# Column sums of a count matrix: TensorE products with a marker column in place of VectorE additions

**Profiler page.** The page is one execution under the profiler, slowest core; times in us unless marked ns, Lnnn a source line. Parts: engine busy times, 40 slices in busy tenths (PEclk is TensorE's granted clock), DMA queues, the critical chain, the costliest instruction groups (busy, mean ns, idle before and its releaser), DMA issues. The chain is left out here.

```text
span 8155.3 us, 115186 instructions
## 1 busy us (share of the span) xinstructions
PE 5465.7 (67%) x24882; PEld 3639.9 (45%) x24883; DVE 4915.4 (60%) x12773; ACT 2339.4 (29%) x10229; POOL 5197.9 (64%) x5046
## 2 busy tenths in 40 slices
PE   2566621113639799456655656655599999999995
PEld 2566610001314444345554545544455555555553
DVE  3677871114528788888888888887544343334344
ACT  0000000000000200257766766767522222222225
POOL 4777777778860420477777777774077777777773
PEclk8777855556869899656666666666655555555555
DMA  9611101222326456233332333335022222222224
GB/s 354 200 8 7 8 5 22 23 37 92 123 72 196 155 192 204 55 81 82 79 79 75 79 78 76 79 79 69 12 57 55 55 55 55 55 55 55 55 55 39
DMA packets 679215, 654.89 MB, mean 80 GB/s; under 512 B 531005, under 2 KB 565018, under 8 KB 670554
## 3 DMA queue, kind: packets, MB, share of 16 engines
q0 software_dynamic: 160640, 230.49, 13.6%
q1 hardware_dynamic: 357758, 302.70, 13.1%
q10 hardware_dynamic: 160348, 116.45, 4.5%
HBM read 522.52 MB, written 126.66 MB: 80 GB/s over the span
## 5 line engine op out<-in xcount | busy, mean ns | idle before, releaser
L782 POOL DMA_INDIRECT big<-tab,big x1664 | 1687.2, 1014 | 1038.7 <-DMA big<-recd_dram 446.6
L796 POOL DMA_INDIRECT g<-tab,rec x1664 | 1573.4, 946 | 840.7 <-issue 466.7
L747 POOL DMA_INDIRECT atab<-x x1568 | 1708.4, 1090 | 595.0 <-issue 499.0
L929 ACT ACTIVATE msg<-big,g 128x32 f32<-128x32 f32 x6656 | 1494.7, 307 | 259.1 <-PE ps L1178 244.0
L1178 PE MATMUL ps<-msg,oh 128*128 128x136 f32 x3328 | 870.4, 405 | 454.4 <-DVE big L1677 352.2
L1826 DVE TENSOR_TENSOR oht<-ps,g 128x256 f32<-128x256 f32 x832 | 353.0, 424 | 1207.1 <-issue 457.0
L1244 PE MATMUL ps<-msg,oh 128*128 128x129 f32 x3328 | 1021.1, 462 | 35.7 <-DVE big L1503 35.5
L1244 PEld LDWEIGHTS ps<-msg,oh 128*128 128x128 f32 x3328 | 775.5, 323 | 577.2 <-ACT msg L969 279.4
L1234 PE MATMUL ps<-w31b,zt 16*128 16x256 f32 x1664 | 1012.8, 710 | 5.1 <-ACT zt L962 5.1
L1077 PE MATMUL ps<-big 128*128 128x512 bf16 (+1 forms) x3224 | 733.1, 380 | 364.7 <-DMA big<-atab 329.1
L1178 PEld LDWEIGHTS ps<-msg,oh 128*128 128x128 f32 x3328 | 673.8, 277 | 581.2 <-issue 329.3
(11 more groups left out here) (354 smaller groups left out, 7688.1 us busy)
## 6 DMA issues: line engine op xcount, KB each, us to landing
big<-atab SPq DMA_DIRECT2D x124, 800.0 KB, 4.8
atab<-big ACTq DMA_DIRECT2D x62, 1568.0 KB, 8.5
big<-atab SPq DMA_DIRECT2D x124, 768.0 KB, 4.6
xr<-drow SPq DMA_DIRECT2D x105, 512.0 KB
big<-tab,big POOLq DMA_INDIRECT x1664
g<-tab,rec POOLq DMA_INDIRECT x1664
atab<-x POOLq DMA_INDIRECT x1568
xr<-lin_dram ACTq DMA_DIRECT2D x832, 8.0 KB
```

The costliest lines, as they stand in the source:

```text
L747: gp.indirect_dma_start(out=atab1, out_offset=bass.IndirectOffsetOnAxis(ap=idxall[:, t:t + 1], axis=0), in_=cntall[:, t:t + 1], in_offset= ...
L782: gp.indirect_dma_start(out=rows[:, s, u, :], out_offset=None, in_=tab2, in_offset=bass.IndirectOffsetOnAxis(ap=recb[:, y, 2 * j + u, 0:1] ...
L796: gp.indirect_dma_start(out=g[:, s, u, 0:D], out_offset=None, in_=table, in_offset=bass.IndirectOffsetOnAxis(ap=rec[:, k, 2 * (q % 2) + u, ...
L929: sc.activation(msg[:, s % 2, u, h * C:h * C + C], rows[:, s, u, h * C:h * C + C], ACT.Copy, scale=wback[:, y, 0, u, j * H + h:j * H + h + 1])
```

**Starting point.**

| | before |
|---|---|
| time, median of 3 runs | 8139.75 us (8138.82 to 8147.05) |
| time of the profiled execution | 8157.13 us |
| its span | 8155.3 us |
| mean granted TensorE clock | 0.654 of full speed |
| busy: PE / DVE / ACT / POOL | 67% / 60% / 29% / 64% |
| POOL, count scatters (L747) | 1568, 113.4 to 2401.1 us |
| DVE, additions of windows in layer 0 (L1540) | 122 of 3425 ns (median), 1972.4 to 2679.5 us |

**Task.**

```python
def _L0_gnn_ref(x, x_clique, node2clique_index, W, b):
    gathered = x_clique[clique_idx]
    summed = jax.ops.segment_sum(gathered, node_idx, num_segments=n_nodes)
    count = jax.ops.segment_sum(jnp.ones((gathered.shape[0],), dtype=x_clique.dtype), node_idx, num_segments=n_nodes)
    mean = summed / jnp.maximum(count, 1.0)[:, None]
    out = mean @ W.T + b
    return out
...
x = _layernorm(x + _L0_gnn_ref(x, L0_gnn_x_clique, edge_index, L0_gnn_W, L0_gnn_b), axis=-1)
```

**Modification.** In the first half of layer 0 VectorE no longer adds the windows. Instead TensorE makes seven more products for each window, all into bank 7 of PSUM: the stationary matrix is seven columns wide, all zero but for a column of ones in place b, so that row b of the result gets the column sums of bank b. After the 62 windows VectorE copies these 7 x 512 sums to `cs`, and 25 small products turn them into columns. The buffers of this half wait for TensorE alone. The second half of layer 0, and layer 1, still use VectorE.

```diff
+BANKS = -(-HALF[0] // 512)
...
+        mark = dinv[:, 0:BANKS].bitcast(BF16)
...
                     if n >= AB:
                         sp.wait_ge(s_apass, n - AB + 1)
-                        sp.wait_ge(s_acol, n - AB + 1)
+                    if n - AB >= NX:
+                        sp.wait_ge(s_acol, n - AB + 2 - NX)
...
+            def columns_of_rows():
+                for w in range(HALF[0] // P):
+                    last = mm(ps[:, 7, w:w + 1], cs[0:BANKS, w % 4 * P:w % 4 * P + P], ident[0:BANKS, w // 4:w // 4 + 1],
+                              start=True, stop=True)
+                last.then_inc(s_deg, 1)
...
+                        if n < NX:
+                            for b in (0, 6, 1, 2, 3, 4, 5):
+                                last = mm(ps[0:BANKS, 7, 0:banks[b]], mark[:, BANKS - 1 - b:2 * BANKS - 1 - b],
+                                          abuf[:, n % AB, b * 512:b * 512 + banks[b]],
+                                          start=(w == b == 0), stop=(w == NX - 1 and b == 5))
                         last.then_inc(s_apass, 1)
...
                         if w == 0 and h:
-                            pe.wait_ge(s_acol, n)
-                            columns(0)
-                pe.wait_ge(s_acol, number(layer, 1, NX))
+                            pe.wait_ge(s_acol, n - NX + 1)
+                            if layer:
+                                columns(0)
+                            else:
+                                columns_of_rows()
+                pe.wait_ge(s_acol, number(layer, 1, NX) - NX + 1)
...
+            link(v.memset(mark[:, BANKS - 1:BANKS], 1.0))
...
             def columns(layer, weighted):
-                for h in range(2):
+                if layer == 0:
+                    dve.wait_ge(s_apass, NX)
+                    v.tensor_copy(cs[0:BANKS, 0:512], ps[0:BANKS, 7, :]).then_inc(s_acol, 1)
+                for h in range(1 - layer, 2):
...
-                        if n:
-                            dve.wait_ge(s_acol, n)
+                        dve.wait_ge(s_acol, n - NX + 1)
```

**After the run.** The edit saved 1.8% of the run time.

| | before | changed |
|---|---|---|
| time, median | 8141.63 us (8138.82 to 8147.05, 4 runs) | 7995.7 us (7994.81 to 7996.66, 4 runs) |
| span of the profiled execution | 8155.3 us | 7993.1 us |
| all count scatters on GpSimd: busy, mean | 1708.4 us, 1090 ns | 1554.3 us, 991 ns |
| last scatter ends | 2402.1 us | 2244.4 us |
| first product of the second half starts | 2439.0 us | 2279.9 us |

The ratio is 0.982 with a 95% interval of 0.9803 to 0.9837: 145.9 us less. In the two traces the second half begins 159.1 us earlier, and after that point they differ by 3 us. So the gain is made before 2280 us and carried through the rest of the kernel unchanged. (The profiled execution of before was 15 us longer than the median of before, so that pair shows some more than the medians do.)

A forecast was written before the change was run, and what follows sets the result against it. GpSimd's scatters, held up by VectorE's additions, were taken to bound the first half of layer 0. The sum 8139.75 - 150 + 4 gave about 7994 us; the forecast was 7998 us, range 7980 to 8045.

The forecast's parts named there:

- GpSimd bounds the half: First half of layer 0: the last two windows load only after GpSimd's last scatter, so TensorE and VectorE wait there.
- The addition stretches the scatter, not the load: First half of layer 0: a scatter takes 0.96 us beside a window's load, 4.00 us once VectorE's addition has started.
- 150 us from the pace, 1.27 us a scatter against 1.95: From 1970 to 2402 us: 221 scatters need 282 us instead of 432, so GpSimd and the half end 150 us earlier.
- TensorE starts on its backlog over 100 us earlier: First half: TensorE no longer waits for VectorE's column sums to free buffers, starting over 100 us earlier, hiding added products.
- Marker products are hidden but for the last two windows, some 4 us: Seven more TensorE products per window, at most 2.5 us, show only in the last two windows after the last scatter: some 4 us.
- Scatters at full pace may land too late beside back-to-back loads: Risk of a smaller gain: GpSimd waits for the step before the last one, not yet seen at this pace.
- One copy and 25 small products in place of the old column products: about nothing: Column sums of the first half: one copy and 25 small products replace the old column products, costing about nothing.

**Why the prediction was right.**

The main cause of the measured outcome: VectorE's additions (two operands in SBUF, 3.49 us each) held up GpSimd's indirect DMAs, on which the end of the first half of layer 0 waits. With 62 such additions put back beside the marker products, with nobody waiting for them, the changed kernel took 8146.94 us, as much as before the change (8147.71 us on the same chip). With 62 operations of the same length that read one SBUF operand in their place it took 7999.49 us.

- "GpSimd bounds the half": right. TensorE waited 31.6 us for the last two windows before and 23.6 us after, and the second half began 159 us earlier because the last scatter ended 158 us earlier.
- "The addition stretches the scatter, not the load": right, and shown. With neither additions nor marker products, and with each buffer freed in the old order, so that windows were loaded at 202 GB/s from 2000 to 2100 us (208 before), 211 scatters passed from 1970 to 2240 us, and 213 in the changed kernel; with the additions put back it was 118. The forecast rested on one place in the trace before: four scatters of 0.96 us while the load was in flight, one of 4.00 us as soon as the addition ran. That place sets the load apart, but the window's products started 0.02 us after the addition (2365.49 against 2365.47 us). What clears them comes right after: the addition ended at 2368.96 us, the products ran on, and the scatter beside them took 0.95 us again.

```profile
2370.09 0.95 POOL L747 DMA_INDIRECT atab<-x  x1 [0.30 <-issue]
...
2370.61 1.51 PE L1077 MATMUL ps<-big,xr 128*128 128x512 bf16 x7
```

- "150 us from the pace, 1.27 us a scatter against 1.95": right. The changed kernel issued 80 in 100 us where 28 went before, the pace of the stretch far from any addition. The profiled pair shows 158 us at the last scatter. The rest of some 6 us fits with the five scatters fewer that were left at 1970 us in the trace after (216 against 221, at 1.27 us), so with where the two executions stood before the additions began; that was not tried. The medians differ by 146 us, which is the forecast sum. That it fits so closely is in part luck: in the pair of traces the spans differ by 162 us, the term of the scatters comes out 8 us larger than forecast, and that of the last two windows smaller.
- "TensorE starts on its backlog over 100 us earlier": right, but it is worth nothing. With TensorE held back until 1971 us again, and without marker products, the kernel took 7996.72 us, as much as the changed kernel (7995.7 us).
- "Marker products are hidden but for the last two windows, some 4 us": right in kind, but the term is too large: from the first product of the last two windows to the first product of the second half it took 2.3 us more than before. Two things were left out of it. First the clock. The forecast read 5.05 us for fourteen products as their time at the half clock and made at most 2.5 us for seven of it. That misreads the line, since the granted clock was 0.50 from 2428 to 2431 us and 0.86 from 2431 to 2434, within and behind these fourteen. Seven of them take 1.35 us at full clock (1838.96 to 1840.31 us), so an estimate for the half clock is twice that, 2.7 us, and 2.5 was no upper bound. But the marker products never met the half clock: in the changed kernel it was 0.50 from 2266 to 2269 us and 1.00 from 2270.60 us, and both blocks came later and took 1.45 us each, 2.9 us together. Second ScalarE. Its copy of the sums, which the second half waits for, also waits until ScalarE has issued two loads of `x`, before the change until 2438.22 us, 0.4 us after the last product. That hides a part: with 61 of the 62 marker blocks left out, this end of the half was only 1.3 us shorter than with them.
- "Scatters at full pace may land too late beside back-to-back loads": this risk did not come up. In the changed kernel GpSimd's longest pause between scatters after 1800 us was 1.7 us, as before, so it waited for the landing of no earlier step for long; the last scatters landed within 16.5 us of the last issue (2244.4 to 2260.85 us), 19.0 us before.
- "One copy and 25 small products in place of the old column products: about nothing": right. The 25 of before took 6.35 us in the trace, the 25 of after 6.18 us, and the copy 0.68 us.

The Trainium skill, page "SBUF — State Buffer", section "Who interferes with whom", says that a VectorE instruction with two SBUF inputs contends with a GpSimd instruction that reads SBUF, since the second input comes through a read interface that they share, and that one with a single SBUF input, outside of certain fast modes, does not. If the issue of a scatter, whose offsets lie in SBUF, counts as such an instruction, the traces agree: an addition with two SBUF operands let one scatter pass in 3.53 us, the operation with one operand let three pass. The same section reports that `tensor_tensor` was not seen to stall DMAs and infers that this is because it takes only the read interface, while making a DMA's descriptors needs the write interface. The measurement here differs for scatters whose offsets lie in SBUF: they took 3.22 us instead of 0.96 us beside a `tensor_tensor`, and the measurement decides.

**What to carry to other kernels.**

When GpSimd issues DMAs on the path that sets the end, look at how long one issue takes with and without each VectorE operation beside it: a slow class of the same instruction (4.00 us against 0.96 us here) points at the operation that holds it up, even where VectorE itself waits for others. Look in the same lines for what else runs beside the slow ones, here TensorE's products, and whether the issue is short again once the operation alone has ended. Work moved from such an operation to an engine that stands idle in that stretch can pay though it is no shorter there: some 90 us of TensorE time more (62 blocks of 1.45 us) bought 146 us. An operation of the same length with one SBUF operand cost GpSimd nothing here (213 scatters in 270 us, as without it), so look at the form of an operation and not at VectorE's busy share.

**What the runs showed of the hardware.**

- Beside back-to-back additions of 3.49 us a scatter goes through once per addition, as if it slipped in at the boundary: the scatters start 3.53 us apart and take 3.22 us, and each ends 0.8 us after an addition's end (for instance 1971.51 + 3.22 = 1974.73 us, where the second addition of the eight ends at 1973.93 us, worked out from 3.52 us each). GpSimd, in turn, did not lengthen the additions: they take 3493 ns on average over 62, and one after the last scatter takes 3.49 us as well (before the change, at 2431.59 us).
- 200 GB/s of window loads on hardware queues and a TensorE at full clock left the issue of a scatter at 0.96 us (79 scatters in 75.89 us from 2000 to 2100 us, in the kernel with TensorE held back and no additions).
- Both operations of the comparison take the same time for 3200 elements (3493 and 3486 ns), so their duration does not tell which of them holds GpSimd up. They differ in the operation and in the bytes read (an f32 and a bf16 element against one bf16 element) as well as in the number of operands; an addition with its second operand outside SBUF was not tried, so that the number of operands is the reason, and not the kind of operation or what it reads, is argued and not shown.
